# Relative scores in memory: padded rows per head, or four heads of a query side by side with the masks put in by GpSimd

## The chip, the cores and the metric

The kernel runs on one core of a Trainium2 chip. Five engines work there, each through its own instruction stream: TensorE (PE, matmuls), VectorE (DVE), ScalarE (ACT), GpSimd (POOL) and SyncE (SP), which here only issues DMAs. They meet at semaphores. The metric is the device time of one execution in microseconds (us); the kernel before takes 1142.04 us in the median of three runs (1141.52 to 1144.42).

## What is computed

One decoder layer: self-attention with relative positions, cross-attention to 77 context rows, and a mixture of eight experts, each behind a layer norm. The change is in the self-attention alone (batch 2, 1024 tokens, 16 heads of width 16):

```python
Q, K, V = (proj(Wq), proj(Wk), proj(Wv))
scores = jnp.einsum('bhqd,bhkd->bhqk', Q, K) / SCALE
idx = jnp.clip(dist, -256, 256) + 256            # dist = key - query
rel_k = pek[idx]
scores = scores + jnp.einsum('bhqd,qkd->bhqk', Q, rel_k) / SCALE
scores = jnp.where(causal[None, None], scores, -jnp.inf)
attn = jax.nn.softmax(scores, axis=-1)
out = jnp.einsum('bhqk,bhkd->bhqd', attn, V) + jnp.einsum('bhqk,qkd->bhqd', attn, pev[idx])
```

Only keys at most 255 behind the query have a relative score of their own; all older ones share one (the clipped part), which the kernel takes as zero by subtracting row 0 of the table beforehand. Keys after the query are masked: their negated score gets 1e30 (BIG).

## The kernel before

**Start.** Tokens come in four groups of 512. For each group DVE and POOL normalise it, PE turns it and projects it to Q, K and V (L1130, L1143, L1153), and ACT, POOL and DVE split Q and K into three bf16 parts each, which SP stores to memory (L423). The input x has two buffers: groups 0 and 1 are loaded at once, groups 2 and 3 (L413) when group 0 or 1 has been normalised, and after whatever SP has issued before. SP issues in program order: inputs and weights (L387 to L395), the padding of the relative scores (L399, L400), the table of relative values (L403 to L406), the table of relative keys (L408), then the groups. After the groups PE folds the cross-attention weights (L1174 to L1187), ACT stores the results (gmat and umat, L611), and SP loads the q and k parts back.

**Attention.** For each of two batches (a hardware loop) there are eight tiles of 128 queries, for each tile 16 heads in four quads c = 0 to 3. For each quad of a tile:

- PE multiplies its q with the 256 table rows (L1213), two heads a bank, and ACT copies to `rel_out` (L633): a query's four heads times 256 values, two buffers.
- SP writes `rel_out` to `rel` in memory (`write_rel`, L454). A row of `rel` belongs to one head and one query: 128 zeros, 256 scores, 127 times BIG, 511 values. The zeros and the BIGs are written once, at the start, for all 32 slots (two tiles' worth of 16 heads).
- SP reads them back skewed (`read_bias`, L465): with a row step of 510 each query's row starts one value earlier, so that column u of `bias` is the same key for all 128 queries. Every read brings 384 values a head and query: the key tile before last, the last one and the query's own.
- DVE adds `bias` to the negated scores in PSUM and takes the row's minimum in one instruction (L835); from tile 3 on a reduction over the older keys goes ahead of it (L828). ACT exponentiates (L640), PE transposes (L1241), DVE and ACT copy, PE multiplies with the values (L1260) and with the relative values (L1283).

Work is ordered by hand: within a tile the loop over 16 heads carries the next tile's relative scores at heads 4, 5, 7, 8, 10, 11, 13, 14 (`PAIR_AT`), and scores, minimum and exponential run two or three heads ahead. On SP a quad's read stands behind the next quad's write, and the last write of a tile is followed by six small loads of q (L447) ahead of the last two reads. `bias` has one buffer: a quad's read waits until DVE has used that quad of the tile before (`s_min`) and until its write has landed (`s_rw`); DVE waits for the read (`s_b`). POOL has nothing to do in the attention but one copy between the batches (L543).

Of the kernel before, what the change touches and what calls it, by code (L numbers as in the profile page):

```python
# [5 lines left out]
F32 = mybir.dt.float32  # L6
# [5 lines left out]
P = 128  # L12
# [34 lines left out]
def decoder_layer(nc, x, ctxT, wqT, wkT, wvT, woT, pekT, pek0, pev, xwqT, xwk, xwv, xwo, xbo, wg, weT, be,  # L47
# [6 lines left out]
    pvrows = nc.dram_tensor("pvrows", (ROW + 1, HD), F32)  # L54
    rel = nc.dram_tensor("rel", (2 * HEADS, P, ROW), F32)
    gmat = nc.dram_tensor("gmat", (P, KC, BATCH, XK), F32)
# [3 lines left out]
    with ctx:  # L60
        def sb(name, shape, dt, where=ctx):
            return where.enter_context(nc.sbuf_tensor(name, shape, dt))

        def sem(name):
            return ctx.enter_context(nc.semaphore(name))
# [31 lines left out]
        pv_in = sb("pv_in", [P, 2, HD], F32, proj)  # L97
        zrow = sb("zrow", [P, P], F32, proj)
        brow = sb("brow", [P, P - 1], F32, proj)
        proj.close()  # L100
# [283 lines left out]
        def _(sp):  # L384
# [8 lines left out]
            for dst, src in ((wq_sb, wqT), (wk_sb, wkT), (wv_sb, wvT)):  # L393
# [3 lines left out]
            sp.wait_ge(s_set, 2)  # L397
            rel_v = rel.ap().rearrange("s r u -> r s u")
# [4 lines left out]
            sp.dma_start(pvrows[0:P, :], zrow[:, 0:HD]).then_inc(s_pvd, 16)  # L403
            sp.dma_start(pvrows[P + REL:ROW + 1, :], zrow[:, 0:HD]).then_inc(s_pvd, 16)
            sp.wait_ge(s_pv, 1)
# [21 lines left out]
            sp.wait_ge(s_vc, TILES // 2)  # L427
            sp.wait_ge(s_pad, 32)
            sp.wait_ge(s_pvd, 48)
# [20 lines left out]
            def write_rel(b, i, c):  # L450

                sp.wait_ge(s_rc, b * (TPB * PAIRS) + (2 * (i * QUADS + c) + 3))
                sl = (i % 2) * HEADS + 4 * c
                sp.dma_start(rel.ap()[sl:sl + 4, :, P:P + REL].rearrange("s r u -> r s u"), rel_out[:, c % 2]  # L454
                             ).then_inc(s_rw[c % 2], 16)

            def read_bias(b, i, c):

                if i > 0:

                    sp.wait_ge(s_min, head_no(b, i - 1, 4 * c + 3) + 2)
                sp.wait_ge(s_rw[c % 2], rel_writes(b, i, c) + 32)
                sl = (i % 2) * HEADS + 4 * c
# [54 lines left out]
        def _(pool):  # L518
# [228 lines left out]
        def _(dve):  # L747
# [3 lines left out]
            nc.vector.memset(half[:, :], -0.5).then_inc(s_set, 1)  # L751
            nc.vector.memset(zrow[:, :], 0.0)
            nc.vector.memset(brow[:, :], BIG).then_inc(s_set, 1)

# [63 lines left out]
            def minimum(b, i, h):  # L818
# [767 lines left out]
```

## Time and profile before

| | us |
|---|---|
| median of three runs | 1142.04 |
| span of the profiled execution (first to last instruction) | 1139.8 |
| PE busy | 896.2 |
| DVE busy | 637.3 |
| ACT busy | 495.8 |
| POOL busy | 45.7 |

The profile gives no time of its own for the profiled execution beside its span; the median stands 2.2 us above the span. By the timeline the span falls into the projections and folded weights (to about 149 us), the wait for the stores and loads ahead of the attention (to 186 us), batch 0 (186 to 464 us), batch 1 (478 to 765 us), then output projection, cross-attention and experts. Busy shares are means over these unlike stages.

### The profile page before, as it was taken

The page shows a single profiled execution, that of the slowest core. Times are in us where ns is not written, and L with a number is a line of the kernel's source. Part 1 is how long each engine was busy: PE and PEld are TensorE (multiplying, and loading weights), DVE is VectorE, ACT ScalarE, POOL GpSimd, SP SyncE. Part 2 cuts the span into 40 slices and gives each one's busy share as a digit, 9 for nine tenths or more (in the row PEclk, how much of TensorE's full clock was granted, in tenths as well). Part 3 has the DMA queues.
Part 4 walks back from the last instruction along what each step waited for, and adds up shares of the span by engine and source line. Part 5 has one row for each costly group of instructions (what it writes and reads, how often), then busy time and mean ns, then how long its engine had stood idle before and what let it go on. Part 6 is the DMA issues. An engine that isn't in the chain of part 4 may idle for free.

```text
span 1139.8 us, 27453 instructions
## 1 busy us (share of the span) xinstructions
PE 896.2 (79%) x8696; PEld 584.9 (51%) x8712; DVE 637.3 (56%) x1672; ACT 495.8 (43%) x1528; POOL 45.7 (4%) x59
## 2 busy tenths in 40 slices
PE   5206921689999999247899999978699999789988
PEld 3104711356666667124566666656477777334443
DVE  5007411357777886023677788845566666355565
ACT  2003322567777765045677777621455554000000
POOL 2003100000000000000000000002200000100000
PEclk9758965589999999657899999998899999799899
DMA  9997799977765441988876565108000000000000
GB/s 133 54 86 240 233 221 217 242 214 207 195 182 147 128 114 39 133 199 239 220 221 165 153 162 146 43 26 320 1 1 0 0 0 0 1 9 18 9 19 19
DMA packets 130613, 135.57 MB, mean 119 GB/s; under 512 B 35343, under 2 KB 126135, under 8 KB 129591
## 3 DMA queue, kind: packets, MB, share of 16 engines
q1 hardware_dynamic: 127856, 128.92, 49.8%
q10 hardware_dynamic: 2630, 5.05, 1.4%
q8 instruction: 70, 1.15, 0.4%
q14 instruction: 57, 0.46, 0.2%
HBM read 82.72 MB, written 51.22 MB: 118 GB/s over the span
## 4 chain that ended last, share of the span: by engine, by line
PE 54%; DMA 14%; DVE 12%; issue 7%; SPq 7%; ACT 3%; DVEq 2%; POOL 1%; POOLq 0%; ACTq 0%
PE ps L1505 8%; PE ps L1241 8%; PE ps L1283 7%; PE ps L1436 6%; PE ps L1410 5%; PE ps L1260 5%; DMA rel<-rel_out 4%; PE ps L1231 4%; DMA bias<-rel 4%; DMA umat<-u_out 3%; SPq L403 3%; DVE far L828 2%; DMA xg<-in_x 2%; SPq L400 2%; DVE pT L848 2%
## 5 line engine op out<-in xcount | busy, mean ns | idle before, releaser
L1241 PE MATMUL ps<-idf,prob 128*128 128x128 f32 x1152 | 182.2, 286 | 41.7 <-DVE pT L848 15.8
L640 ACT ACTIVATE prob<-ps,low 128x128 f32<-128x128 f32 (+7 forms) x256 | 191.4, 749 | 54.0 <-DVE low L835 51.7
L1241 PEld LDWEIGHTS ps<-idf,prob 128*128 128x128 f32 x1152 | 136.0, 145 | 91.9 <-DVE pT L848 47.0
L1505 PE MATMUL ps<-we_sb,h3T 128*128 128x512 f32 x256 | 126.0, 635 | 0.3
L835 DVE CUSTOM_DVE_ANT_0 ps<-ps,bias,far 128x384 f32<-128x384 f32 x160 | 100.1, 626 | 31.0 <-DVE far L828 31.0
L655 ACT COPY bandT<-ps 128x384 f32<-128x384 f32 (+2 forms) x192 | 87.3, 455 | 63.9 <-PE ps L1241 62.8
L1231 PE MATMUL ps<-k,q 96*128 96x512 bf16 (+3 forms) x384 | 111.4, 347 | 2.9 <-DVE zb L815 1.3
L1213 PE MATMUL ps<-p,q 96*128 96x256 bf16 x256 | 56.2, 310 | 73.1 <-ACT rel_out L633 50.8
L633 ACT COPY rel_out<-ps 128x512 f32<-128x512 f32 x128 | 74.8, 591 | 87.9 <-DMA rel<-rel_out 44.1
L828 DVE TENSOR_REDUCE far<-ps 128x1 f32<-128x128 f32 (+4 forms) x160 | 88.3, 552 | 26.8 <-PE ps L1231 20.5
L705 ACT ACTIVATE xp<-ps,xlow 128x77 f32<-128x77 f32 x256 | 78.8, 360 | 42.6 <-DVE xlow L958 42.6
L835 DVE CUSTOM_DVE_ANT_0 ps<-ps,bias 128x128 f32<-128x128 f32 (+2 forms) x96 | 40.7, 435 | 99.4 <-DMA bias<-rel 72.3
L1283 PE MATMUL ps<-bandT,pvt 128*64 128x64 f32 x2688 | 93.1, 226 | 2.4 <-issue 1.3
L1283 PEld LDWEIGHTS ps<-bandT,pvt 128*64 128x64 f32 x2688 | 84.7, 140 | 13.9 <-issue 9.5
L1085 DVE SCALAR_TENSOR_TENSOR x<-ps,wgt,x 128x256 f32 (+1 forms) x128 | 61.9, 484 | 49.6 <-DVE x L1085 20.3
L848 DVE COPY pT<-ps 128x512 f32<-128x512 f32 (+3 forms) x144 | 79.7, 553 | 3.9 <-PE ps L1241 3.8
L1505 PEld LDWEIGHTS ps<-we_sb,h3T 128*128 128x128 f32 x256 | 47.9, 199 | 50.7 <-issue 47.6
L1436 PE MATMUL ps<-u_sb,xpT 128*128 128x256 f32 (+1 forms) x320 | 71.8, 379 | 1.7 <-DVE xpT L976 1.7
L1410 PE MATMUL ps<-g_sb,h2s 128*128 128x462 f32 (+1 forms) x192 | 71.3, 522 | 1.7 <-POOL h2s L564 1.7
L1213 PEld LDWEIGHTS ps<-p,q 96*128 96x128 bf16 x256 | 21.5, 103 | 89.7 <-ACT rel_out L633 58.1
L1436 PEld LDWEIGHTS ps<-u_sb,xpT 128*128 128x128 f32 (+1 forms) x320 | 60.8, 190 | 11.4 <-DVE xpT L976 1.9
L1260 PE MATMUL ps<-bandT,v_b 128*16 128x128 f32 x1344 | 63.9, 287 | 0.0
(145 smaller groups left out, 1045.2 us busy)
## 6 DMA issues: line engine op xcount, KB each, us to landing
bias<-rel SPq DMA_DIRECT2D x64, 768.0 KB, 6.7
rel<-rel_out SPq DMA_DIRECT2D x64, 512.0 KB, 5.6
q<-qparts SPq DMA_DIRECT2D x96, 64.0 KB, 3.6
k<-kparts SPq DMA_DIRECT2D x12, 512.0 KB, 18.9
qparts<-parts SPq DMA_DIRECT2D x8, 384.0 KB, 5.7
kparts<-parts SPq DMA_DIRECT2D x8, 384.0 KB, 4.9
pvt<-pvrows SPq DMA_DIRECT2D x3, 1024.0 KB, 7.8
gmat<-g_out ACTq DMA_DIRECT2D x1, 2464.0 KB
```

The costliest lines, as they stand in the source:

```text
L640: nc.scalar.activation(probs_of(i, h, 0, (i + 1) * P), score(i, h), ACT.Exp, bias=low[:, h % 4:h % 4 + 1], scale=-1.0, accum_out=rsum[:, i ...
L655: ins = nc.scalar.copy(to, ps[:, T_BANK + 1, (a - k0) * P:(z - k0) * P].rearrange("p (k n) -> p k n", n=P))
L828: nc.vector.tensor_reduce(far[:, h % 2:h % 2 + 1], score(i, h)[:, 0:w0], AX.X, ALU.min).then_inc(s_far, 1)
L835: nc.vector.tensor_tensor_reduce(s, s, bias[:, h, BAND - (K - w0):BAND], 1.0, first, ALU.add, ALU.min, low[:, h % 4:h % 4 + 1]).then_inc(s ...
L848: ins = nc.vector.tensor_copy(to, ps[:, T_BANK, (a - k0) * P:(z - k0) * P].rearrange("p (k n) -> p k n", n=P))
L1231: mm = pe.matmul(score(i, h)[:, n0:n1], q6[:, i % 2, h, :], k6[:, h, n0:n1], start=True, stop=True)
L1241: mm = pe.transpose(ps[:, T_BANK + bank, (kb - k0) * P:(kb - k0 + 1) * P], probs_of(i, h, kb * P, (kb + 1) * P), idf[:, :])
L1260: mm = pe.matmul(ps[32 * k:32 * k + HD, O_BANK, c * P:(c + 1) * P], v_b[:, kb, h * HD:(h + 1) * HD], probs, start=False, stop=False, skip_ ...
L1283: mm = pe.matmul(ps[64 * e:64 * e + 64, quarter_bank(i, g), a * 64:(a + 1) * 64].rearrange("p (h q) -> p h q", q=4), pvt[:, blk, (P - 4 - ...
L1410: mm = pe.matmul(ps[:, n, 0:(h1 - h0) * NCTX], h2s[:, u, kc, :], g_sb[:, kc, u, h0 * NCTX:h1 * NCTX], start=(kc == 0), stop=(kc == KC - 1))
L1436: mm = pe.matmul(ps[:, 6 + u, 0:D], xpT[0:w, u, c, :], u_sb[0:w, u, c, :], start=(c == 0), stop=(c == XCH - 1))
L1505: mm = pe.matmul(ps[:, q, :], h3T[:, v, at:at + P], we_sb[:, kc, q * BANK:(q + 1) * BANK], start=(kc == 0), stop=(kc == KC - 1))
```

## The change

The padding goes: a row of `rel` is now a query's four heads side by side, 4 x 256 values, without gaps, and a slot is a quad (eight slots, each with 16 values in front, the only ones set to zero at the start). A write is one run of 4 KB a query in place of four of 1 KB. A read takes runs of 384 values with a row step of 1023 and a head step of 256, so its edges now bring in values of a neighbouring head or row. POOL overwrites these on chip: in the own key tile everything after the query becomes BIG, and from tile 2 on everything clipped in the oldest tile becomes 0, each by one `affine_select` over 4 x 128 values a partition. For tiles 0 and 1 a read brings only the 128 or 256 columns that the tile uses. DVE waits for POOL (`s_bm`) in place of the read.

```diff
-    rel = nc.dram_tensor("rel", (2 * HEADS, P, ROW), F32)
+    rel = nc.dram_tensor("rel", (2 * QUADS, FRONT + P * 4 * REL), F32)
...
-            sp.dma_start(rel_v[:, :, 0:P], zrow[:, :].unsqueeze(1).broadcast_to([P, 2 * HEADS, P])).then_inc(s_pad, 16)
-            sp.dma_start(rel_v[:, :, P + REL:ROW], brow[:, :].unsqueeze(1).broadcast_to([P, 2 * HEADS, P - 1])
-                         ).then_inc(s_pad, 16)
...
+            sp.dma_start(rel.ap()[:, 0:FRONT], zrow[0:2 * QUADS, 0:FRONT]).then_inc(s_pad, 16)
...
-                sl = (i % 2) * HEADS + 4 * c
-                sp.dma_start(rel.ap()[sl:sl + 4, :, P:P + REL].rearrange("s r u -> r s u"), rel_out[:, c % 2]
-                             ).then_inc(s_rw[c % 2], 16)
+                sl = (i % 2) * QUADS + c
+                sp.dma_start(rel.ap()[sl, FRONT:FRONT + P * 4 * REL].rearrange("(r u) -> r u", r=P),
+                             rel_out[:, c % 2].rearrange("p s u -> p (s u)")).then_inc(s_rw[c % 2], 16)
...
-                src = bass.AP(tensor=rel, offset=sl * (P * ROW) + 127, ap=[[ROW - 1, P], [P * ROW, 4], [1, BAND]])
-                sp.dma_start(bias[:, 4 * c:4 * c + 4, :], src).then_inc(s_b[c], 16)
+                lo = max(0, 2 - i) * P
+                src = bass.AP(tensor=rel, offset=sl * (FRONT + P * 4 * REL) + FRONT - 1 + lo,
+                              ap=[[4 * REL - 1, P], [REL, 4], [1, BAND - lo]])
+                sp.dma_start(bias[:, 4 * c:4 * c + 4, lo:BAND], src).then_inc(s_b[c], 16)
...
+            def bound_bias(b, i, c):
+                pool.wait_ge(s_b[c], 16 * (b * TPB + i + 1))
+                own = bias[:, 4 * c:4 * c + 4, 2 * P:3 * P]
+                ins = nc.gpsimd.affine_select(own, own, [[0, 4], [-1, P]], ALU.is_ge, BIG, base=0, channel_multiplier=1)
+                if i >= 2:
+                    old = bias[:, 4 * c:4 * c + 4, 0:P]
+                    ins = nc.gpsimd.affine_select(old, old, [[0, 4], [1, P]], ALU.is_ge, 0.0, base=-1,
+                                                  channel_multiplier=-1)
+                ins.then_inc(s_bm, 1)
...
+            bound_batch(0)
             pool.wait_ge(s_av, TPB * QUADS + 2)
             nc.gpsimd.tensor_copy(v_b[:, :, :], x1[:, TPB:TILES, :]).then_inc(s_vb, 1)
+            bound_batch(1)
...
-                    dve.wait_ge(s_b[h // 4], b * (16 * TPB) + (16 * i + 16))
+                    dve.wait_ge(s_bm, b * (TPB * QUADS) + (i * QUADS + h // 4 + 1))
```

`bound_batch` runs `bound_bias` over the eight tiles and four quads of a batch.

On SP at the start, before (`xg` is x, `zrow` and `brow` hold the zeros and BIGs, `pvrows` and `pparts` are the tables in memory):

```order
L395 DMA xg<-in_x 128x4x256
L399 DMA rel<-zrow 128x32x128 [waits s_set]
L400 DMA rel<-brow 128x32x127
L403 DMA pvrows<-zrow 128x16
L404 DMA pvrows<-zrow 128x16
L406 DMA pvrows<-pv_in 128x2x16 [waits s_pv]
L408 DMA pparts<-pk_parts 16x3x256 [waits s_pkp]
L413 DMA xg<-in_x 128x4x256 [waits s_h]
```

And in the changed kernel:

```order
L396 DMA xg<-in_x 128x4x256
L399 DMA rel<-zrow 8x16 [waits s_set]
L400 DMA pvrows<-zrow 128x16
L401 DMA pvrows<-zrow 128x16
L403 DMA pvrows<-pv_in 128x2x16 [waits s_pv]
L405 DMA pparts<-pk_parts 16x3x256 [waits s_pkp]
L410 DMA xg<-in_x 128x4x256 [waits s_h]
```

Two DMAs of 128 x 32 rows have given way to one of 8 x 16 values; the order is otherwise the same.

On POOL, between the last cast of the projections (L536, in the changed kernel L535) and the copy between the batches, before:

```order
L536 CAST parts<-rest 128x512 [waits s_rest] x8
L543 COPY v_b<-x 128x2048 [waits s_vc,s_av]
L549 TENSOR_SCALAR rstd<-mv 128x4 [waits s_agg2,s_wo]
L551 TENSOR_TENSOR rstd<-rstd,half 128x4 [waits s_var2]
L555 TENSOR_TENSOR x<-x,bo 128x1024 [waits s_h2]
```

And in the changed kernel (tile 1's third quad to tile 2's second):

```order
L545 AFFINE_SELECT bias<-bias 128x4x128 [waits s_b2]
L545 AFFINE_SELECT bias<-bias 128x4x128 [waits s_b3]
L545 AFFINE_SELECT bias<-bias 128x4x128 [waits s_b0]
L548 AFFINE_SELECT bias<-bias 128x4x128
L545 AFFINE_SELECT bias<-bias 128x4x128 [waits s_b1]
L548 AFFINE_SELECT bias<-bias 128x4x128
```

Each quad's read now has one select behind it (tiles 0 and 1) or two (tiles 2 to 7), 112 over both batches. On DVE the first minimum of a quad waits for `s_bm` where it waited for `s_b`; no row moves there.

## Rows read from the trace of the kernel before

**Rows 1.** Chain that ended last, in order of time, first 190 us: start, length, what.

```profile
6.38 19.69 SPq L400
26.11 37.20 SPq L403
64.99 21.67 DMA xg<-in_x
...
148.66 37.50 DMA umat<-u_out
```

**Rows 2.** Timeline of DVE and PE in the projections: start, length, engine, line, instruction [idle before].

```profile
29.67 3.70 PE L1143 MATMUL ps<-hT,wq_sb 128*128 128x512 f32 x8 [1.43 <-DVE hT L787]
...
86.69 1.41 DVE L758 BATCH_NORM_STATS2 st<-xg 128x6 f32<-128x256 f32 x4 [57.07 <-DMA xg<-in_x]
...
100.01 3.70 PE L1143 MATMUL ps<-hT,wq_sb 128*128 128x512 f32 x8 [2.32 <-DVE hT L787]
...
113.19 3.70 PE L1143 MATMUL ps<-hT,wq_sb 128*128 128x512 f32 x8 [1.71 <-DVE hT L787]
```

**Rows 3.** DMA issues: what, count, KB each, median us from issue to landing.

```profile
bias<-rel SPq DMA_DIRECT2D x64, 768.0 KB, 6.7
rel<-rel_out SPq DMA_DIRECT2D x64, 512.0 KB, 5.6
...
rel<-zrow SPq DMA_DIRECT2D x1, 2048.0 KB, 36.3
...
rel<-brow SPq DMA_DIRECT2D x1, 2032.0 KB, 79.1
```

**Rows 4.** Batch 0 by tile (0, 2, 3, 4, 5): stretch, length, busy us per engine, clock, DMA share, GB/s.

```profile
192.00:215.00 23.00, 12.66 (x70) 6.45 (x72) 7.24 (x40) 11.55 (x46) 0.00 (x0) 0.50 0.98 230
...
240.40:264.80 24.40, 21.88 (x295) 13.94 (x296) 15.80 (x48) 17.50 (x49) 0.00 (x0) 0.93 0.84 230
264.80:293.50 28.70, 27.19 (x429) 18.36 (x428) 22.00 (x70) 21.00 (x56) 0.00 (x0) 1.00 0.79 208
293.50:326.30 32.80, 31.30 (x485) 21.21 (x484) 24.67 (x72) 24.39 (x57) 0.00 (x0) 1.00 0.69 181
326.30:363.30 37.00, 35.41 (x541) 24.41 (x540) 28.90 (x71) 26.96 (x58) 0.00 (x0) 1.00 0.60 164
```

**Rows 5.** Chain that ended last, in order of time, in the attention's first tiles.

```profile
200.65 8.02 DMA rel<-rel_out
208.69 6.04 DMA bias<-rel
...
232.33 7.89 DMA bias<-rel
...
479.55 7.17 DMA rel<-rel_out
```

**Rows 6.** DVE timeline, batch 0: first minima of quads in tiles 2, 3 and 4.

```profile
240.40 0.57 DVE L835 CUSTOM_DVE_ANT_0 ps<-ps,bias 128x384 f32<-128x384 f32 x1 [3.79 <-DMA bias<-rel]
...
252.72 0.57 DVE L835 CUSTOM_DVE_ANT_0 ps<-ps,bias 128x384 f32<-128x384 f32 x1 [2.47 <-DMA bias<-rel]
...
264.81 0.63 DVE L835 CUSTOM_DVE_ANT_0 ps<-ps,bias,far 128x384 f32<-128x384 f32 x1 [0.19 <-DVE far L828]
...
293.56 0.62 DVE L835 CUSTOM_DVE_ANT_0 ps<-ps,bias,far 128x384 f32<-128x384 f32 x1 [0.19 <-DVE far L828]
```

**Rows 7.** SP timeline, batch 0: read of tile 4's first quad.

```profile
284.09 0.36 SPq L465 DMA_DIRECT2D bias<-rel  x1
```

**Rows 8.** POOL's groups by line: what, shapes, count, busy us, mean ns, idle before.

```profile
L536 POOL CAST parts<-rest 128x512 bf16<-128x512 f32 x16 | 14.5, 911 | 23.6 <-DVE rest L794 23.6
L555 POOL TENSOR_TENSOR x<-x,bo 128x1024 f32<-128x1024 f32 x4 | 9.4, 2356 | 6.0 <-DVE h L945 6.0
...
L568 POOL TENSOR_TENSOR rstd<-rstd,half 128x16 f32<-128x16 f32 x1 | 2.9, 2926 | 0.1
L543 POOL COPY v_b<-x 128x2048 f32<-128x2048 f32 x1 | 1.9, 1897 | 329.1 <-PE ps L1260 329.1
```

More of the change, by code:

```diff
@@ L28 @@
 ROW = 127 + BAND
+FRONT = 16
 XH, XD = 16, 64
@@ L97, in decoder_layer @@
         pv_in = sb("pv_in", [P, 2, HD], F32, proj)
-        zrow = sb("zrow", [P, P], F32, proj)
-        brow = sb("brow", [P, P - 1], F32, proj)
+        zrow = sb("zrow", [P, HD], F32, proj)
         proj.close()
@@ L211, in decoder_layer @@
         s_b = [sem(f"s_b{c}") for c in range(QUADS)]
+        s_bm = sem("s_bm")
         s_r, s_s, s_far = sem("s_r"), sem("s_s"), sem("s_far")
@@ L397, in _ @@
             sp.wait_ge(s_set, 2)
-            rel_v = rel.ap().rearrange("s r u -> r s u")
-            sp.dma_start(rel_v[:, :, 0:P], zrow[:, :].unsqueeze(1).broadcast_to([P, 2 * HEADS, P])).then_inc(s_pad, 16)
-            sp.dma_start(rel_v[:, :, P + REL:ROW], brow[:, :].unsqueeze(1).broadcast_to([P, 2 * HEADS, P - 1])
-                         ).then_inc(s_pad, 16)
-            sp.dma_start(pvrows[0:P, :], zrow[:, 0:HD]).then_inc(s_pvd, 16)
-            sp.dma_start(pvrows[P + REL:ROW + 1, :], zrow[:, 0:HD]).then_inc(s_pvd, 16)
+            sp.dma_start(rel.ap()[:, 0:FRONT], zrow[0:2 * QUADS, 0:FRONT]).then_inc(s_pad, 16)
+            sp.dma_start(pvrows[0:P, :], zrow[:, :]).then_inc(s_pvd, 16)
+            sp.dma_start(pvrows[P + REL:ROW + 1, :], zrow[:, :]).then_inc(s_pvd, 16)
             sp.wait_ge(s_pv, 1)
@@ L427, in _ @@
             sp.wait_ge(s_vc, TILES // 2)
-            sp.wait_ge(s_pad, 32)
+            sp.wait_ge(s_pad, 16)
             sp.wait_ge(s_pvd, 48)
@@ L462, in read_bias @@
                 sp.wait_ge(s_rw[c % 2], rel_writes(b, i, c) + 32)
-                sl = (i % 2) * HEADS + 4 * c
-                src = bass.AP(tensor=rel, offset=sl * (P * ROW) + 127, ap=[[ROW - 1, P], [P * ROW, 4], [1, BAND]])
-                sp.dma_start(bias[:, 4 * c:4 * c + 4, :], src).then_inc(s_b[c], 16)
+                sl = (i % 2) * QUADS + c
+                lo = max(0, 2 - i) * P
+                src = bass.AP(tensor=rel, offset=sl * (FRONT + P * 4 * REL) + FRONT - 1 + lo,
+                              ap=[[4 * REL - 1, P], [REL, 4], [1, BAND - lo]])
+                sp.dma_start(bias[:, 4 * c:4 * c + 4, lo:BAND], src).then_inc(s_b[c], 16)
             with sp.Fori(0, BATCH) as b:
@@ L540, in _, with bound_batch @@
             pool.sem_inc(s_vb, 1)
+            def bound_bias(b, i, c):
[7 more added lines that the diff above has]
+                ins.then_inc(s_bm, 1)
+            def bound_batch(b):
+                for i in range(TPB):
+                    for c in range(QUADS):
+                        bound_bias(b, i, c)
+            bound_batch(0)
             pool.wait_ge(s_av, TPB * QUADS + 2)
             nc.gpsimd.tensor_copy(v_b[:, :, :], x1[:, TPB:TILES, :]).then_inc(s_vb, 1)
+            bound_batch(1)
             pool.wait_ge(s_wo, 32)
@@ L751, in _ @@
             nc.vector.memset(half[:, :], -0.5).then_inc(s_set, 1)
-            nc.vector.memset(zrow[:, :], 0.0)
-            nc.vector.memset(brow[:, :], BIG).then_inc(s_set, 1)
+            nc.vector.memset(zrow[:, :], 0.0).then_inc(s_set, 1)
             def normalise(g):
```

## The prediction

> **What bounds the kernel now.** I read the chain of waits in order of time first. It shows where the end is set before any compute does: from 6 to 63 us it runs through the issue of two instructions on SP, 19.69 and 37.20 us long [rows 1]. The chain names the line that sat behind, but what held it is the padding: an issue on SP takes long when the DMAs ahead of it have not been taken up, and ahead stood the two pads, which landed 36.3 and 79.1 us after their issue [rows 3]. The chain goes on with a load of x, 21.67 us for 512 KB [rows 1], which stands behind them on the same queue. The timeline of DVE and PE then shows what that costs: DVE idles 57.07 us until this x has landed, and PE, which began group 1's projection at 29.67, begins group 2's at 100.01, though from group 2 to group 3 it needs only 13.18 us (100.01 to 113.19) [rows 2].
>
> Next come the attention's first tiles. The stretches by tile show tile 0 with a DMA share of 0.98 at 230 GB/s and PE busy 12.66 of 23.0 us; in tile 2 PE is busy 21.88 of 24.4, in tile 3 27.19 of 28.7, in tile 4 31.30 of 32.8 [rows 4]. So the DMAs bind tiles 0 and 1, the chain of write, read and minimum still binds tile 2, and from tile 4 on PE does. The chain agrees: in tiles 0 to 2 it goes through writes and reads of 5 to 8 us [rows 5], and DVE's first minimum of a quad in tile 2 waits for the read (3.79 and 2.47 us idle) [rows 6].
>
> **The change at the start.** Both pads go; the eight rows of 64 bytes that stay cost one more short issue. The x of group 2 can then go out as soon as the two small tables are stored, before group 0 is projected, and even at its crowded 21.67 us it would be there about when DVE asks for it, after 29.67; uncrowded it has most of that time in hand. Group 2's projection then follows group 1's at the normal step: 29.67 + 13.18 = 42.85 in place of 100.01, so **57.2 us** go. What is late next is the ordinary step of a group itself. The step contains the stores of the parts, which stood behind the pads too, and between 100.01 and 113.19 it was not held by them. The work behind it, up to the umat store on the chain (37.50 us [rows 1]), has no pad in its queue and the same bytes as before, so I carry the 57.2 through to the attention unchanged.
>
> **The change in the attention.** Three things are added or moved, and a query tile sees them as follows.
>
> A *select* on POOL stands between each read's landing and DVE's minimum. No row shows one. Nearest is the cast of 128 x 512, 0.91 us; a copy of 2048 columns takes 1.90, so 0.47 for 512; an addition of two inputs takes 2.36 for 1024, so 1.18 for 512 [rows 8]. I take 1.0, above the cast, because the select also makes an index to compare, and keep 0.47 and 1.18 as the ends. A handover through a semaphore costs about 0.19 (DVE's idle time between the far reduction and the minimum [rows 6]); I add 0.3 for the extra one. One select then lengthens the path by 1.3 us (tiles 0 and 1), two by 2.3 (from tile 2 on). On POOL itself nothing stands behind them: its copy between the batches comes after the last quad, and a tile's eight selects, 8 x 1.0 us, lie far below the tile's 24 us and more. Nobody else waits for POOL there.
>
> The *Trainium skill*, GPSIMD Engine Reference, "Performance pitfalls for Q7 kernels", gives 2.03 cycles an element for a compare and select, 1.03 when it is unrolled, at 1.2 GHz; I estimate 0.87 and 0.44 us for 512 from it, with which the sum below would be about 1079 and 1068. Its section "Instruction dispatch" adds some 6 us for the first call of a freshly loaded kernel, which would make it 1088; no row of the kernel before shows such a first call.
>
> A *write* is one run of 4 KB a query instead of four of 1 KB: the same 512 KB, median 5.6 us [rows 3]. I bound its gain by 0 and 2 us and let it save 0.5 where reads run beside it. A *read* of tile 0 is a third as long, of tile 1 two thirds; from tile 2 on it has the same 768 KB, and its runs still start off any boundary, so I take it as equal at 6.7 us [rows 3].
>
> By tile, for batch 0, along the chain that binds there:
> - First read: about 2.0 us shorter (768 KB to 256 KB), one select: -2.0 + 1.3 = -0.7.
> - Tile 0 to tile 1: 2.1 MB less to read, which at 230 GB/s [rows 4] is 9.1 us if bytes alone decide. The chain that is left, write 8.02 and read 6.04 [rows 5], I put at 4.2 and 3.6 plus 1.3 for the select, 5.0 less, and 2.0 more for the quads that come closer together: **-7.0**.
> - Tile 1 to tile 2: its chain has a read of tile 1 (-1.3 for the shorter run, +1.3 for the select) and a read of tile 2 (7.89 [rows 5], -0.6 with lighter writes beside it, two selects +2.3): **+1.7**.
> - Tile 2 to tile 3: from 240.40 over 252.72 to 264.81 [rows 6] the chain holds two reads, each after a write that itself follows a minimum: 2 x 2.3 - 0.5 = **+4.1**.
> - Tile 3 to tile 4: the same chain, but here it has slack: tile 4's first read is issued at 284.09 [rows 7], lands 6.7 later at about 290.8, and DVE takes it at 293.56 less 0.6 for the far reduction [rows 6], 2.1 us later: 4.1 - 2.1 = **+2.0**.
> - Tiles 5 to 7: more slack with every tile, as tiles grow (32.8, 37.0 us [rows 4]) and the read does not: 0.
>
> Sum: +0.1. Batch 1 runs the same chain, but its first write stands on the path behind nothing but k loads (7.17 [rows 5]); I let it save 2.2 and the first read 0.6 more, which makes -2.7. Together the attention gives **-2.6**: what the shorter reads bring in tiles 0 and 1, the selects take back in tiles 2 and 3.
>
> The profiled execution would go from a span of 1139.8 to 1139.8 - 57.2 - 2.6 = 1080.0; the median stands 2.2 above the span, so I predict **1082**. Thirteen selects a batch lie on that path, 26 in all: each 0.1 us of the select's price moves the time by 2.6. At 0.47 the sum is 1068, somewhat more since tile 3's PE has only 1.5 us to give; at 1.18 it is 1087; at 2.0, 1108.
>
> **The rivals.**
> *The selects bind POOL.* POOL is the one engine whose price per element spreads: 0.9 ns in a copy, but the power function takes 2.93 us for 16 columns, 0.18 us for each [rows 8]. If a select costs s, a tile's two selects in each of four quads cost 8 s, and once that is over the tile's length it is the tile's length. The 57.2 are used up when 8 s - 24.4, 8 s - 28.7, 8 s - 32.8 and 8 s - 37.0 [rows 4] add up to 28.6 for each batch, that is from s = 4.7 us. At 5.1 it would be 2 x 40.3 us more, less 57.2: 1165, slower than before. For it: nothing on POOL here makes an index, so no row excludes it. Against: every plain operation on 512 columns is under 1.2 us. The GPSIMD Engine Reference of the Trainium skill, "Elementwise", has about 12 cycles an element for code that branches on data; for 512 I estimate 5.1 us from it, which is this case. 0.04.
> *The selects are heavy but don't bind POOL*, 1.5 to 2.5 us: the chain of tiles 2 to 4 pays, 1092 to 1120. 0.19.
> *The early tiles gain more*: selects near 0.5 us, writes 2 us quicker, tile 0 near the 9.1 us of its bytes: 1058 to 1074. 0.18.
> *The pads covered another wait.* If half of the 57.2 is only handed on, to the stores of the parts that share the queue with the loads of x, it gives about 1112. Against: group 2's step had those stores and loads too and took 13.18. 0.04.
> *My forecast*, 1074 to 1092: 0.55.
>
> **How the numbers follow.** The range 1066 to 1104 takes the forecast, two thirds of the light and two thirds of the heavy case: 0.8. A difference of 0.3% is about what a measurement of this kernel can tell from none. Slower by more than that is the POOL-bound case, 0.04, less a sliver around its break-even point that I give to no change, 0.01 with what is taken from the rest; everything else is faster, 0.95.
>
> **What would show it.** The chain's first 60 us should hold no issue on SP over a few microseconds, and group 2's projection should begin near 43 us; if it begins over 50, the step from the pads to the 57.2 is wrong. The attention should begin near 129 us instead of 186. POOL's group of selects gives the price directly: a mean of 1.0 us, 112 of them. Tile 0 should take about 16 us instead of 23, tile 2 about 4 more than 24.4, and DVE's waits before the minimum should name POOL, down to tile 4. If tile 2 is not longer, either the select is cheap or the write saved more than I allow; if tiles 5 to 7 are longer, POOL binds.

## The result and the profile after

The changed kernel takes 1061.01 us (1056.61 to 1065.59) where the kernel before takes 1142.38 (1141.52 to 1144.42) on the same chip: a ratio of 0.929, interval 0.9252 to 0.9328. That is faster, as predicted, but 21 us below the prediction's 1082 and below its range (1066 to 1104). The profiled execution took 1056.93 with a span of 1055.2, which is 84.6 below the span before.

The chain of waits in order of time (start, length, what), as [rows 1] of before:

```profile
0.92 4.04 DMA xg<-in_x
13.76 8.92 PE ps L1160 x16
28.42 7.15 PE ps L1160 x16
41.59 7.15 PE ps L1160 x16
...
91.91 36.01 DMA umat<-u_out
129.06 4.40 DMA bias<-rel
```

No long issue on SP is left in the start: before 62 us the longest one in the chain takes 0.02 us. PE's projections (L1160) follow each other by 13.2 us, group 2's begins at 41.59 where it began at 100.01 [rows 2], and the umat store (36.01 us, before 37.50) starts 57 us earlier.

The transfers of the attention, as [rows 3] (count, KB each, median us from issue to landing):

```profile
bias<-rel SPq DMA_DIRECT2D x48, 768.0 KB, 6.0
rel<-rel_out SPq DMA_DIRECT2D x64, 512.0 KB, 3.3
...
bias<-rel SPq DMA_DIRECT2D x8, 512.0 KB, 4.4
...
bias<-rel SPq DMA_DIRECT2D x8, 256.0 KB, 3.2
```

A write went from 5.6 to 3.3 us, a full read from 6.7 to 6.0, and the short reads of tiles 0 and 1 land in 3.2 and 4.4.

Batch 0 by tile (0, 2, 3, 4), as [rows 4]: stretch, length, busy us of PE, PEld, DVE, ACT, POOL, clock, DMA share, GB/s:

```profile
132.20:146.60 14.40, 12.06 (x63) 6.21 (x64) 7.43 (x39) 11.26 (x46) 2.54 (x4) 0.50 0.68 236
...
171.10:195.50 24.40, 20.17 (x293) 13.27 (x294) 15.61 (x49) 17.41 (x49) 4.88 (x8) 1.00 0.64 207
195.50:224.20 28.70, 27.72 (x431) 18.41 (x430) 21.56 (x71) 21.10 (x56) 4.88 (x8) 1.00 0.69 218
224.20:256.90 32.70, 31.19 (x485) 21.21 (x484) 24.64 (x72) 24.37 (x57) 4.88 (x8) 1.00 0.55 181
```

Tile 0 takes 14.4 us in place of 23.0, and its DMA engines are no longer full (0.68 in place of 0.98). Tiles 2, 3 and 4 take what they took before, although each quad now has two selects. Those, in the groups of the page (what, shapes, count, busy us, mean ns, idle before), and DVE's minimum behind them:

```profile
L545 POOL TENSOR_SCALAR_AFFINE_SELECT bias<-bias 128x512 f32<-128x512 f32 x64 | 40.6, 634 | 458.9 <-DMA bias<-rel 458.9
L852 DVE CUSTOM_DVE_ANT_0 ps<-ps,bias 128x128 f32<-128x128 f32 (+2 forms) x96 | 40.8, 435 | 74.8 <-POOL bias L545 37.8
...
L548 POOL TENSOR_SCALAR_AFFINE_SELECT bias<-bias 128x512 f32<-128x512 f32 x48 | 30.4, 634 | 0.0
```

A select takes 0.634 us, 112 of them. DVE's minimum now names POOL where it named the read, in tiles 0 to 2. Its timeline in the first tiles shows how far that reaches, as [rows 6] (start, length, engine, line, instruction, idle before):

```profile
132.19 0.30 DVE L852 CUSTOM_DVE_ANT_0 ps<-ps,bias 128x128 f32<-128x128 f32 x1 [3.88 <-POOL bias L545]
...
171.08 0.57 DVE L852 CUSTOM_DVE_ANT_0 ps<-ps,bias 128x384 f32<-128x384 f32 x1 [3.58 <-POOL bias L548]
...
194.96 0.29 DVE L845 TENSOR_REDUCE far<-ps 128x1 f32<-128x128 f32 x1 [0.72 <-POOL bias L548]
195.44 0.62 DVE L852 CUSTOM_DVE_ANT_0 ps<-ps,bias,far 128x384 f32<-128x384 f32 x1 [0.19 <-DVE far L845]
...
223.56 0.42 DVE L845 TENSOR_REDUCE far<-ps 128x1 f32<-128x256 f32 x1 [1.43 <-PE ps L1248]
224.18 0.62 DVE L852 CUSTOM_DVE_ANT_0 ps<-ps,bias,far 128x384 f32<-128x384 f32 x1 [0.19 <-DVE far L845]
```

In tile 3 the minimum waits for DVE's own reduction over the older keys, as it did before, and that reduction waits for the selects, where it waited for the read before:

```profile
264.33 0.29 DVE L828 TENSOR_REDUCE far<-ps 128x1 f32<-128x128 f32 x1 [1.17 <-DMA bias<-rel]
```

In tile 4 the reduction waits for PE's scores, 1.43 us before and after. So DVE waits for the selects up to tile 3 and no further.

The 84.6 us of the span, by the first minimum of each tile (before, after, difference, what was predicted):

| stretch | before | after | difference | predicted |
|---|---|---|---|---|
| start to batch 0's first read issued | 186.3 | 128.0 | -58.3 | -57.2 |
| first read to first minimum | 5.5 | 4.2 | -1.3 | -0.7 |
| tile 0 to 1, batch 0 | 23.1 | 14.4 | -8.7 | -7.0 |
| tile 1 to 2 | 25.5 | 24.5 | -1.0 | +1.7 |
| tile 2 to 3 | 24.4 | 24.4 | 0.0 | +4.1 |
| tile 3 to 4 | 28.7 | 28.7 | 0.0 | +2.0 |
| last quad of batch 0 to first minimum of batch 1 | 55.9 | 52.1 | -3.8 | -3.5 |
| batch 1, tiles 0 to 4, together | 102.7 | 93.0 | -9.7 | +0.8 |
| the rest | | | -1.8 | 0 |

### The profile page after: what moved, and what is told of

Same layout as the page of the kernel before. It is cut to its first block, busy times and chain, and to the rows that moved or that the text cites. A ratio compares the mean times of both kernels' runs of the same rounds, so it can differ in the third digit from the quotient of the medians.

```text
span 1055.2 us, 27628 instructions
## 1 busy us (share of the span) xinstructions
PE 886.9 (84%) x8696; PEld 581.0 (55%) x8712; DVE 637.4 (60%) x1671; ACT 495.8 (47%) x1528; POOL 114.4 (11%) x171
## 4 chain that ended last, share of the span: by engine, by line
PE 59%; DVE 14%; DMA 9%; issue 8%; ACT 3%; DVEq 2%; POOL 2%; SPq 2%; POOLq 0%; ACTq 0%
PE ps L1258 9%; PE ps L1522 8%; PE ps L1300 7%; PE ps L1453 6%; PE ps L1427 6%; PE ps L1277 5%; DMA bias<-rel 5%; PE ps L1248 5%; DMA umat<-u_out 3%; PE ps L1160 3%; DVE far L845 2%; DVE x L1102 2%; PE ps L1230 2%; DVE pT L865 2%; PE ps L1442 1%
## 5 line engine op out<-in xcount | busy, mean ns | idle before, releaser
L1258 PE MATMUL ps<-idf,prob 128*128 128x128 f32 x1152 | 181.4, 285 | 31.7 <-DVE pT L865 16.7
L1522 PE MATMUL ps<-we_sb,h3T 128*128 128x512 f32 x256 | 123.1, 623 | 0.3
L1300 PEld LDWEIGHTS ps<-bandT,pvt 128*64 128x64 f32 x2688 | 84.4, 139 | 14.4 <-issue 9.8
L1102 DVE SCALAR_TENSOR_TENSOR x<-ps,wgt,x 128x256 f32 (+1 forms) x128 | 62.0, 484 | 48.1 <-DVE x L1102 22.5
L545 POOL TENSOR_SCALAR_AFFINE_SELECT bias<-bias 128x512 f32<-128x512 f32 x64 | 40.6, 634 | 458.9 <-DMA bias<-rel 458.9
```

The source lines that it names most:

```text
L1258: mm = pe.transpose(ps[:, T_BANK + bank, (kb - k0) * P:(kb - k0 + 1) * P], probs_of(i, h, kb * P, (kb + 1) * P), idf[:, :])
L1300: mm = pe.matmul(ps[64 * e:64 * e + 64, quarter_bank(i, g), a * 64:(a + 1) * 64].rearrange("p (h q) -> p h q", q=4), pvt[:, blk, (P - 4 - ...
L1522: mm = pe.matmul(ps[:, q, :], h3T[:, v, at:at + P], we_sb[:, kc, q * BANK:(q + 1) * BANK], start=(kc == 0), stop=(kc == KC - 1))
```

## The experiments

Each ran on a chip beside the kernel before; ratios are to that. "Changed" means the changed kernel.

| run | what | median us | ratio, interval |
|---|---|---|---|
| pads_back | changed, pads of before to an unread buffer | 1113.21 | 0.975, 0.9713 to 0.9786 |
| pads_512 | the same, rows of 512 values | 1059.04 | 0.9305, 0.9259 to 0.9352 |
| pads_508 | the same, second pad 508 bytes | 1057.88 | 0.9303, 0.928 to 0.9325 |
| pads_512_off | rows of 512, 60 bytes off | 1075.27 | 0.9441, 0.939 to 0.9492 |
| pads_64 | rows of 528 | 1063.05 | 0.9334, 0.928 to 0.9387 |
| no_select | changed, no selects | 1053.13 | 0.9218, 0.9187 to 0.9248 |
| selects_x3 | three selects for one | 1098.15 | 0.9637, 0.9601 to 0.9674 |
| selects_x8 | eight for one | 1274.84 | 1.1173, 1.1108 to 1.1237 |
| full_reads | 384 columns in every tile | 1067.25 | 0.9347, 0.9311 to 0.9383 |
| heads_1k | writes of 1 KB, on boundaries | 1065.16 | 0.9333, 0.9287 to 0.9379 |
| heads_1k_off | the same, 60 bytes off | 1068.47 | 0.937, 0.9327 to 0.9412 |
| front_15 | writes of 4 KB, 60 bytes off | 1065.68 | 0.9343, 0.93 to 0.9386 |
| old_form | heads_1k_off and full reads | 1077.56 | 0.9459, 0.942 to 0.9498 |
| row512 | before, one value more a row | 1061.11 | 0.9331, 0.9311 to 0.9352 |
| row512_short | the same, short reads in tiles 0 and 1 | 1052.98 | 0.9263, 0.9242 to 0.9283 |
| k_split | changed, k loads from two queues | 1064.07 | 0.9314, 0.9277 to 0.935 |

### What the pads cost, and why

```diff
+    padded = nc.dram_tensor("padded", (2 * HEADS, P, ROW), F32)
...
+            sp.dma_start(pad_v[:, :, 0:P], zrow[:, :].unsqueeze(1).broadcast_to([P, 2 * HEADS, P])).then_inc(s_pad, 16)
+            sp.dma_start(pad_v[:, :, P + REL:ROW], brow[:, :].unsqueeze(1).broadcast_to([P, 2 * HEADS, P - 1])
+                         ).then_inc(s_pad, 16)
```

> The changed kernel with the two pads of the kernel before written at the start again, to a tensor that nobody reads; the attention is untouched. Theory (the pads alone held the start, 58 us, and the other 23 us are the attention's): 1061 + 58 = 1119 us, the attention from its first read to its end as long as in the changed kernel. Rival (the pads also slowed the attention, so that their going is worth all 81): about 1142.

The pads alone bring 52 us back in the median, and the folded weights begin at 129.3 in place of 67.1; the attention behind them keeps its gains. So the start is what the prediction said. SP's timeline (start, length, line, what) has the long issues again: the second pad's stands behind the first pad, and that of the small row of zeros (`pvrows`) behind the second:

```profile
6.80 20.12 SPq L404 DMA_DIRECT2D padded<-brow  x1
26.97 44.72 SPq L406 DMA_DIRECT2D pvrows<-zrow  x1
```

The same two pads in rows of 512 values:

```diff
-    padded = nc.dram_tensor("padded", (2 * HEADS, P, ROW), F32)
+    padded = nc.dram_tensor("padded", (2 * HEADS, P, BANK), F32)
...
-            sp.dma_start(pad_v[:, :, P + REL:ROW], brow[:, :].unsqueeze(1).broadcast_to([P, 2 * HEADS, P - 1])
+            sp.dma_start(pad_v[:, :, P + REL:BANK], brow[:, :].unsqueeze(1).broadcast_to([P, 2 * HEADS, P])
```

> The changed kernel with two pads written at the start again, to a buffer nobody reads, but of rows of 512 values, so that each pad is 128 x 32 runs of 512 bytes that start on a multiple of 512 bytes (the run with the pads of before has 512 and 508 bytes, rows 2044 bytes apart). Theory A, the number of runs and the queue decide: the same loss as with the pads of before, the folded weights begin near 129 us and the time is 1113 within 6. Theory B, runs off the boundaries and of 508 bytes decide: the pads land in well under half the time, the folded weights begin between 67 and 90 us, and the time is 1061 to 1085.

They cost nothing that can be measured. The queue holds as many runs and slightly more bytes, but the issues end at 21.5 us, in time for group 2's x:

```profile
6.81 8.34 SPq L404 DMA_DIRECT2D padded<-brow  x1
15.18 6.29 SPq L406 DMA_DIRECT2D pvrows<-zrow  x1
```

So not the pads, but their form held the start. Three further forms of the same buffer: a second pad of 127 values in rows of 512 (508 bytes, on boundaries); rows of 512 that begin 15 values in; rows of 528, on multiples of 64 bytes only.

> The changed kernel with two pads to a buffer nobody reads, in rows of 512 values as in the run whose pads cost nothing, but the second pad has 127 values a run (508 bytes): every run still starts on a multiple of 512 bytes, and only the length differs. Theory A, the length below 512 bytes is what costs: the second pad alone brings the long issues back, the folded weights begin at 100 us or later, 1090 to 1115. Theory B, starts off the boundaries (and runs that cross them) are what costs: no loss, folded weights at 67 us, 1061 within 5.

> The changed kernel with the two pads of 128 x 32 runs of 512 bytes to a buffer nobody reads, rows 2048 bytes apart, as in the run whose pads cost nothing, but the whole buffer's rows begin 60 bytes behind a multiple of 512. Theory A, the start off the boundary costs by itself: the issues behind the pads grow from 8 and 6 us towards the 20 and 45 of the pads in rows of 511, the folded weights begin later than 90 us, 1085 to 1120. Theory B, it is the row step of 2044 bytes (every row begins elsewhere, some runs share a 64-byte piece with a neighbour): no loss, folded weights near 67 us, 1061 within 5.

> The changed kernel with the two pads of 128 x 32 runs of 512 bytes to a buffer nobody reads, in rows of 528 values: the runs begin on multiples of 64 bytes, but in 15 of 16 rows (rows 2112 bytes apart) they begin on no multiple of 512 or 128 bytes alone decides. Theory A, pieces of 64 bytes that are written in part are the cost: no loss, issues of 8 and 6 us behind the pads, folded weights at 67 us, 1061 within 5. Theory B, multiples of 512 bytes matter: issues of 12 us or more, folded weights at 75 us or later, 1068 to 1115.

SP's timeline of the run with rows of 512 that begin 60 bytes off:

```profile
6.80 12.03 SPq L404 DMA_DIRECT2D padded<-brow  x1
18.87 14.80 SPq L406 DMA_DIRECT2D pvrows<-zrow  x1
```

and with rows of 528:

```profile
6.81 7.99 SPq L404 DMA_DIRECT2D padded<-brow  x1
14.85 7.21 SPq L406 DMA_DIRECT2D pvrows<-zrow  x1
```

In the run with the 508-byte pad the two issues take 8.33 and 7.14 us: theory A of that run falls, the length is not what holds the start. Sixty bytes off a boundary cost 14 us; multiples of 64 that are none of 512 cost the kernel nothing (folded weights at 67.8). So a start on a multiple of 64 bytes is enough here for runs of 508 and 512 bytes; smaller multiples weren't tried, and starts are counted from the buffer's own beginning. In the queue both forms do cost a little: the two small rows of zeros behind the pads land 5.5 us after their issue in the median behind runs of 512 bytes on boundaries, 7.0 in rows of 528, 8.7 with the 508-byte pad, 14.2 sixty bytes off and 30.4 in rows of 511 values. The *Trainium skill*, DMA: Bandwidth & Descriptors, "Specifications", asks for at least 512 B for full rate and tells of read-modify-write below; its section "How a descriptor splits into AXI transactions" has pieces that begin on multiples of 256 B, told of reads. The 8.7 and 7.0 us may be these two, but neither the length nor the 256 decides the time here. Rows of 511 values cost four times what a constant 60 bytes cost (62 us at the folded weights against 14); with their step of 2044 bytes each row begins at another place. What of that makes the difference wasn't separated.

### What the selects cost

```diff
-            bound_batch(0)
...
-            bound_batch(1)
...
-                    dve.wait_ge(s_bm, b * (TPB * QUADS) + (i * QUADS + h // 4 + 1))
+                    dve.wait_ge(s_b[h // 4], b * (16 * TPB) + (16 * i + 16))
```

> The changed kernel without POOL's selects: DVE waits for the read as before, and the columns beyond the edges keep a neighbour's values, so the mask and the clipped part are left out of the scores. By the slope of my sum (3 single and 5 double selects on the path of each batch at 0.63 us each and 0.3 for the handover): 2 x (3 x 0.95 + 5 x 1.54) = 21 us faster, 1040. Theory now (from tile 3 on PE sets the length, selects are paid in tiles 0 to 2 alone): 10 to 14 us faster, 1047 to 1051. Rival (the selects are hidden): 1061.

Without them the median is 8 us lower, less than the 10 to 14 expected, and the span of the profiled execution 3. Tile 2 to 3 takes 23.7 and 22.5 in place of 24.4 and 24.6, tile 3 to 4 takes 29.0 without them and 28.7 and 28.8 with them. The prediction charged 4.1 and 2.0 a batch there.

```diff
+            def repeat(select):
+                for n in range(3 - 1):
+                    select().then_inc(s_bx, 1)
+                    again[0] += 1
+                    pool.wait_ge(s_bx, again[0])
+                return select()
```

> The changed kernel with each select done three times (the same result), with a wait between: the select's price goes from 0.63 to about 2.1 us. By the slope of my sum (26 selects on the path): 26 x 1.45 = 38 us slower, 1099. Theory now (the path has slack in PE's time from tile 3 on, but 1.5 us a select uses it up): 25 to 40 slower. POOL does not bind: 8 x 2.1 = 17 us of a tile's 24.

Three selects with the waits between them take 2.04 to 2.19 us. The time rises by 37, and the prediction's slope (26 selects on the path) gives 26 x 1.47 = 38: beyond the slack that the first select uses, the count comes out right in the sum. Tiles 2 to 3 and 3 to 4 now take 30.8 and 35.2.

> The changed kernel with each select done eight times (the same result), so that its price is about 5.4 us. The rival of the prediction (POOL binds; break-even at 4.7 us): each tile from 2 on takes at least 8 x 5.4 = 43 us in place of 24 to 41, that is 2 x (19 + 15 + 11 + 6 + 2) = 106 us more than the changed kernel or more, about 1170 to 1190 and slower than the kernel before. If the tiles stay under 40 us, POOL does not bind as I put it.

Eight take 5.55 to 6.08. The groups on POOL, and the stretch of tile 2 in batch 0:

```profile
L555 POOL TENSOR_SCALAR_AFFINE_SELECT bias<-bias 128x512 f32<-128x512 f32 x512 | 324.4, 634 | 202.6 <-DMA bias<-rel 136.7 <-POOL bias L555 2.3
```

```profile
203.70:250.60 46.90, 29.79 (x316) 18.92 (x317) 15.79 (x49) 17.74 (x49) 40.58 (x65) 0.71 0.37 122
```

The tile lasts 46.9 us, and 8 x 5.8 is 46.4: POOL binds, as that rival had it, and the time lies 85 us above this run's expectation. The rival's point was off too: on a straight line between the runs of 2.1 us (1098) and 5.8 us (1275) the time of before, some 1139, is met at 3.0 us, not at 4.7. That is an estimate: if the cost steepens between the two, the point lies somewhat higher, and no run lies between. The rival's sum left out tiles 0 and 1 (tile 0 takes 26.6 here) and what the chain pays before POOL is full.

### What the reads and writes brought

```diff
-                lo = max(0, 2 - i) * P
+                lo = 0
```

> The changed kernel with reads of 384 columns in tiles 0 and 1 too. Theory (the early tiles gain from lighter writes and from shorter reads alike): 8 to 14 us slower, 1069 to 1075. Rival (the attention's gain is the bytes of these reads alone): about 23 us slower, 1084.

The short reads are worth 6 us in the medians, by intervals that overlap, and less than the 8 to 14 expected; tile 0 to 1 takes 16.7 and 17.4 without them in place of 14.4 and 15.3.

Three other forms of the write: a stretch of memory for each head (runs of 1 KB, rows close together), the same 60 bytes off, and the change's own runs of 4 KB 60 bytes off (`FRONT = 15`).

```diff
-    rel = nc.dram_tensor("rel", (2 * QUADS, FRONT + P * 4 * REL), F32)
+    rel = nc.dram_tensor("rel", (2 * HEADS, 16 + P * REL), F32)
...
-                              ap=[[4 * REL - 1, P], [REL, 4], [1, BAND - lo]])
+                              ap=[[REL - 1, P], [16 + P * REL, 4], [1, BAND - lo]])
```

> The changed kernel, but with a plane of rel for each head, so that a write is again four runs of 1 KB a query (on 64-byte boundaries) and reads, selects and the start stay as changed. Theory (the longer runs make the write lighter: 3.3 instead of 5.6 us in the median): writes near 4.5 to 5.5 us, 5 to 12 us slower than the changed kernel, 1066 to 1073. Rival (the boundary makes it, not the length): writes at 3.3, 1061.

> As the kernel with a plane for each head, but every run starts 4 bytes before a boundary, as most runs of the kernel before lay off one. Theory (length decides): like the one on boundaries, 1066 to 1073. Rival (the boundary decides): writes at 5 to 6 us and 8 to 15 us slower than the changed kernel, 1069 to 1076.

> The changed kernel with 15 in place of 16 values in front of a slot: the runs of 4 KB start 4 bytes before a boundary. Theory (length decides): 1061, writes near 3.3 us. Rival (the boundary decides): writes at 5 us or more, 5 to 15 us slower.

The median write lands in 3.3 us in the changed kernel, 3.7 in runs of 1 KB, 4.2 in runs of 1 KB off the boundary and 4.7 in runs of 4 KB off it, against 5.6 in before's rows of 2044 bytes [rows 3]. A run four times as long is worth 0.4 us, the boundary 0.5 to 1.4: the 4.5 to 5.5 us that length alone was expected to cost did not come. In the medians the three are 4, 7 and 5 us above the changed kernel, with intervals that overlap.

Full reads and 60 bytes off together, which is the form of before but for the gaps between rows:

```diff
+    rel = nc.dram_tensor("rel", (2 * HEADS, 15 + P * REL), F32)
...
+                lo = 0
...
+                              ap=[[REL - 1, P], [15 + P * REL, 4], [1, BAND - lo]])
```

> The changed kernel with the attention's transfers in the form of before as far as the selects allow it: each head has its own stretch of memory (writes of four runs of 1 KB a query, 60 bytes off the boundaries) and every read takes all 384 columns. What is left of the change is the start without pads, the selects, and rows of a head without gaps between them. If the two separate results add (full reads +6, runs off the boundary +7 in the medians), 1072 to 1078. If the gaps between rows cost by themselves, this run stays below the kernel before less the pads plus the selects (1142 - 58 + 8 = 1092) by that price: at 1088 to 1096 the gaps cost nothing and the two other results do more together than apart.

1077.56: the separate results add (1061 + 6 + 7 = 1074, within 4). What is missing to the 1092 of before less pads plus selects, 14 us (20 if the pads count 52, as in their own run), goes with the rows of 2044 bytes, the one thing in the attention's transfers that is left. This is by subtraction.

### One value a row

If the boundary decides, the kernel before needs only that:

```diff
-    rel = nc.dram_tensor("rel", (2 * HEADS, P, ROW), F32)
+    rel = nc.dram_tensor("rel", (2 * HEADS, P, BANK), F32)
...
-            sp.dma_start(rel_v[:, :, P + REL:ROW], brow[:, :].unsqueeze(1).broadcast_to([P, 2 * HEADS, P - 1])
+            sp.dma_start(rel_v[:, :, P + REL:BANK], brow[:, :].unsqueeze(1).broadcast_to([P, 2 * HEADS, P])
...
-                src = bass.AP(tensor=rel, offset=sl * (P * ROW) + 127, ap=[[ROW - 1, P], [P * ROW, 4], [1, BAND]])
+                src = bass.AP(tensor=rel, offset=sl * (P * BANK) + 127, ap=[[BANK - 1, P], [P * BANK, 4], [1, BAND]])
```

> The kernel before with one size changed: a row of the padded scores has 512 values in place of 511 (the BIGs 128 in place of 127), so that rows, pads and scores all start on multiples of 512 bytes; the reads' row step is 511. No selects, no short reads, the pads stay. Theory A, the pads and the writes cost what they did because of their boundaries: the start is as short as without pads (folded weights begin near 67 us), the writes land in 3.1 to 3.9 us in place of 5.3 to 5.7, and the time is the 1142 less 58 less 5 to 10 for the writes: 1072 to 1079. Theory B, it was the pads' 8 MB and 8192 runs, and the pads on boundaries cost nothing in the earlier run only because nothing waited for them: here the first write of the scores waits for both, and the time is 1090 to 1135.

Four bytes a row give what the whole change gives: 1061.11, ratio 0.9331, and less than the expectation's 1072 to 1079. Its transfers, with pads that land in 11.7 and 17.2 us (36.3 and 79.1 before, [rows 3]):

```profile
bias<-rel SPq DMA_DIRECT2D x64, 768.0 KB, 6.0
rel<-rel_out SPq DMA_DIRECT2D x64, 512.0 KB, 3.6
...
rel<-zrow SPq DMA_DIRECT2D x1, 2048.0 KB, 11.7
rel<-brow SPq DMA_DIRECT2D x1, 2048.0 KB, 17.2
```

and tile 0 of batch 0, in the columns of [rows 4]:

```profile
133.60:150.20 16.60, 12.78 (x72) 6.49 (x73) 7.41 (x39) 11.34 (x46) 0.00 (x0) 0.50 0.96 324
```

This tile moves the same bytes as before, with the DMA engines as full (0.96, before 0.98), at 324 GB/s in place of 230. The reads' row step moves along, from 2040 to 2044 bytes. With full reads and runs of 1 KB sixty bytes off (old_form) tile 0 takes 19.7 us at a share of 0.93 and 279 GB/s; with full reads and runs of 4 KB on boundaries (full_reads) it takes 16.7 us at 316. So the 230 of [rows 4], which the prediction took for the rate of the DMA engines, was the rate of writes off the boundaries with reads beside them. That is where the expectation fell short: it took the writes' own saving, while the reads that share the engines gain as well, and tile 0 to 1 falls from 23.1 to 16.6 with no byte less.

With the short reads on top:

```diff
+                lo = max(0, 2 - i) * P
+                src = bass.AP(tensor=rel, offset=sl * (P * BANK) + 127 + lo, ap=[[BANK - 1, P], [P * BANK, 4], [1, BAND - lo]])
+                sp.dma_start(bias[:, 4 * c:4 * c + 4, lo:BAND], src).then_inc(s_b[c], 16)
```

> The same, with the shorter reads of tiles 0 and 1 from the changed kernel (the columns that these tiles don't use aren't read). If the parts add, 6 below the run with full reads, and beside the changed kernel it lacks the selects (-8 in the medians, -3 in the spans) and has writes of 1 KB on a boundary (+0 to +4): 1054 to 1066. If below 1056.6, the fastest execution of the changed kernel, in the median, it beats both kernels; if above 1066, rows of 2048 bytes read with a step of 2044 cost more than the rows without gaps.

> The changed kernel once more, beside the next run on the same chip. Theory A, its own layout adds nothing to what one value a row and the shorter reads give: 0 to 8 us above the next run. Theory B, it adds something: below it.

> The kernel before with rows of 512 values and shorter reads in tiles 0 and 1, once more, beside the changed kernel on the same chip. Theory A: 1050 to 1058, 0 to 8 us below the changed kernel, since POOL's selects are not there. Theory B: above it.

On one chip the changed kernel takes 1060.17 (1054.33 to 1063.86; ratio 0.9308, 0.9265 to 0.935) and this one 1052.36 (1050.65 to 1054.9; ratio 0.9241, 0.9204 to 0.9278). The intervals of the ratios overlap; the medians lie 7.8 us apart, as the changed kernel and the one without selects did. So this version, six lines away from the kernel before, has the lowest median of those that compute the whole layer. DVE's first minimum in it waits for the read itself:

```profile
131.13 0.30 DVE L836 CUSTOM_DVE_ANT_0 ps<-ps,bias 128x128 f32<-128x128 f32 x1 [2.82 <-DMA bias<-rel]
```

### A try at the turn between the batches

In the changed kernel PE still stands for 13.3 us between the batches while the k parts are loaded. Three of the six loads went to ACT's queue:

```diff
-                for n in range(len(K_SLOTS)):
+                for n in range(0, len(K_SLOTS), 2):
...
+                for n in range(1, len(K_SLOTS), 2):
+                    src_v = kparts.ap()[K_SLOTS[n]].rearrange("(h d) n -> d h n", d=HD)
+                    act.dma_start(k6[n * HD:(n + 1) * HD, :, :], src_v[:, :, bass.ds(b * SEQ, SEQ)]).then_inc(s_k, 16)
```

> The changed kernel with one more change: of the six loads of the k parts ahead of each batch, three (other partitions) are issued from ACT's queue instead of SP's. Theory A: a load to 16 partitions is limited by those partitions, so two queues load two of them at once; the first read of batch 0 is issued near 118 to 125 us (128 before) and the gap of 13 us that PE has between the batches shrinks by 5 to 10; 1040 to 1058. Theory B: the DMA engines' bytes or the stores of umat ahead bind; the first read stays at 128 us, the turn at 52 us, and the time at 1061 within 5.

Theory B holds: 1064.07, no gain. The chain in order of time goes through ACT's issues, then a first write that takes 14 us in the crowd, and the gap at the turn is unchanged:

```profile
94.55 15.22 ACTq L688
112.45 13.95 DMA rel<-rel_out
...
399.10 13.83 issue
```

The gap may not be the k loads' at all. In the kernel the first matmul behind it waits for loads of q and for other engines, not for k, and in the changed kernel it starts at 409.83, while the last two k loads land at 410.48 and 414.30. The profile names nothing that ends the gap (issue), which is 13.3 us long in the kernel before too. What ends it stays open.

## Why the prediction was wrong

**The start** held: 58.3 us for 57.2, group 2's projection at 41.6 for 43, the attention at 128 for 129. The prediction named the pads rightly as what held SP; that it was their four odd bytes it did not ask, though a row of 511 values stood in the diff.

**The select** cost 0.634 us, not 1.0; it lies inside the ends of 0.47 and 1.18, between the copy and the cast of [rows 8]. With one select the minimum starts about 1.0 us after the read has landed, with two 1.54 in the first quad of tile 2 (171.08, the read landed at 169.54), where it was 0.2 before: 0.8 and 1.4 more, for the 1.3 and 2.3 of the prediction. Put into its sum (three single and five double selects a batch) these give about 12 us less, 1070, inside its range: the other 9 us are not the selects'. The *Trainium skill*, GPSIMD Engine Reference, "Performance pitfalls for Q7 kernels", gives 1.03 and 2.03 cycles an element, an estimate of 0.44 and 0.87 us; the measured 0.634 stands between. The first select of the program began at 131.34, 0.14 us after its read had landed, and took 0.64: the 6 us that "Instruction dispatch" has for a first call aren't in this trace.

**The tiles behind it** are the step that failed: +1.7, +4.1 and +2.0 a batch from tile 1 to tile 4, measured -1.0, 0.0 and 0.0 in batch 0 and -2.2, -0.1 and +0.1 in batch 1. That is 18.8 of the 24.8 us by which the sum missed the span's -84.6. Tile 2 to 3 of batch 0 shows the steps, by [rows 6] and these lines, before:

```profile
242.87 4.53 SPq L447 DMA_DIRECT2D q<-qparts  x6
247.93 1.00 SPq L465 DMA_DIRECT2D bias<-rel  x2
...
257.49 6.82 DMA bias<-rel
```

and after:

```profile
173.51 3.19 SPq L444 DMA_DIRECT2D q<-qparts  x6
177.22 1.77 SPq L464 DMA_DIRECT2D bias<-rel  x2
183.79 0.57 DVE L852 CUSTOM_DVE_ANT_0 ps<-ps,bias 128x384 f32<-128x384 f32 x1 [4.06 <-POOL bias L548]
...
188.54 5.03 DMA bias<-rel
```

| step | before | after | difference |
|---|---|---|---|
| tile 2's first minimum to the issue of its third read | 7.53 | 6.14 | -1.39 |
| that read's issue to its minimum | 4.79 | 6.57 | +1.78 |
| that minimum to the issue of tile 3's first read | 4.77 | 4.75 | 0.0 |
| tile 3's first read | 6.82 | 5.03 | -1.79 |
| its landing to tile 3's first minimum | 0.50 | 1.87 | +1.37 |

Two terms were mis-sized, both the same way. The selects were put at 2.3 a quad and cost 1.4, twice. And the transfers got too little: the reads from tile 2 on were taken as equal, and the writes were given 0.5 us, between bounds of 0 and 2, where one saves 2.3 in the median. On this chain tile 3's first read alone is 1.8 us quicker (1.7 in batch 1), and the six loads of q that SP issues ahead of tile 2's third read pass 1.3 us sooner (0.3 in batch 1, where that third read is quicker too). Less 0.4 by which the third read is longer in batch 0, that gives the 2 x 1.4 back.

The path was misread as well. The prediction has both reads behind a write. Before the change that is so for tile 3's first read, issued as its write landed, but tile 2's third read stands behind the loads of q. After it tile 3's first read no longer waits for its write, which lands 0.5 to 1.3 us ahead of the read's issue, though it takes no less time than before (4.8 and 5.5 us, before 5.2 and 4.9). So here the writes' gain shows in the read beside them: with the 4 KB runs sixty bytes off, tile 3's first read takes 5.7 and 6.0 us in place of 5.0; without selects it takes 5.1 and 4.9. Tile 1 to 2 is alike: its last read takes 6.34 us for 7.89, where 0.6 was allowed. In tile 3 to 4 the selects fit into the slack of 2.1 that the prediction had read there.

**Tiles 0 and 1** gained 8.7 and 7.5 us where 7.0 was put; not the bytes alone, as the run with full reads shows (16.7): the larger part is the writes' boundary, which the prediction didn't have.

**The turn** came out right (-3.8 for -3.5), in part by luck: its first write saved 2.6 us for 2.2, its first read 3.2 for 2.6, its select cost 0.8 for 1.3, and 1.2 us more went ahead of the write, which the prediction didn't have. About 2 us more went behind the attention, in work that the change doesn't touch (398.7 us from the last quad to the end, 400.8 before).

**The rivals.** What happened is the rival that gave the early tiles more, with selects near 0.5, writes 2 us quicker and 1058 to 1074: it had 0.18. The range ended at 1066, in the middle of that case. That the pads covered another wait and that the selects are heavy both fell, by the profile after; that they bind POOL was a true mechanism with too late a point.

## What to carry to other kernels

Before taking a transfer away, look at where its runs begin: here the same pads cost 52 us in rows of 2044 bytes and nothing that can be measured in rows of 2048, and one value a row did for the kernel before what a new layout with 112 extra instructions did. A rate at a full DMA share, like 230 GB/s at 0.98, is the price of that access pattern and no ceiling. And where a wait is added behind a transfer, size what the same change does to the transfers with the same care, also to those that only run beside it: the reads that the prediction left as they were gave back what the selects cost, and erring on the dark side for both cost the prediction its range.

## What the runs showed of the hardware

- Writes to memory in runs of 508 and 512 bytes: with starts on multiples of 64 bytes 8192 of them were handed over in 14.6 to 15.5 us of issues on SP, 60 bytes off in 26.8, in rows of 2044 bytes in 64.8. Runs of 508 bytes on boundaries delay what stands behind them by some 3 us against 512 (landings of 8.7 and 5.5 us).
- The same transfers of a tile at full or nearly full DMA share: 230 GB/s (share 0.98) with 1 KB writes in rows of 2044 bytes, 279 (0.93) with 1 KB writes sixty bytes off, 324 (0.96) with 1 KB writes in rows of 2048 bytes.
- Runs of 1 KB and 4 KB into the same 512 KB differ by 0.4 us in the median landing; the start off the boundary adds 0.5 to 1.4.
- An `affine_select` over 128 x 512 fp32 in place on POOL takes 0.634 us, and the first one in the program is as quick as the last.
